# Attention 1 of a small vision tower: q and k projected directly in transposed form, with the weights as the stationary operand

**Profile.** The page is one execution under the profiler, slowest core; times in us unless marked ns, Lnnn a source line. Parts: engine busy times, 40 slices in busy tenths (PEclk is TensorE's granted clock), DMA queues, the critical chain, the costliest instruction groups (busy, mean ns, idle before and its releaser), DMA issues.

```text
span 131.9 us, 2064 instructions; the slowest of 8 cores (129.7 to 131.9 us)
## 1 busy us (share of the span) xinstructions
PE 112.3 (85%) x799; PEld 74.6 (57%) x799; DVE 71.8 (54%) x166; ACT 40.0 (30%) x96; POOL 31.4 (24%) x39
## 2 busy tenths in 40 slices
PE   7985987757989999999999930986888889999990
PEld 7863556516558788944343401975557744447770
DVE  0031382534652942698589999997455524545201
ACT  4000342056502461314589923000035212234100
POOL 2001010100210715960078449520301103000000
PEclk9999999996797555555699999599999999999999
DMA  4999999999999999971000000000000000000000
GB/s 121 198 297 285 346 325 324 339 336 346 344 299 344 363 341 316 340 285 48 0 2 0 0 0 0 0 0 5 0 0 0 5 2 0 0 0 5 0 0 15
DMA packets 3681, 18.56 MB, mean 141 GB/s; under 512 B 428, under 2 KB 1356, under 8 KB 2264
## 3 DMA queue, kind: packets, MB, share of 16 engines
q1 hardware_dynamic: 3672, 18.44, 43.0%
HBM read 18.39 MB, written 0.05 MB: 140 GB/s over the span
## 4 chain that ended last, share of the span: by engine, by line
PE 56%; DMA 15%; DVE 11%; issue 8%; SPq 5%; ACT 3%; DVEq 0%
DMA w_scan<-in_scan 15%; PE PS L976 8%; PE PS L1223 7%; PE PS L1355 6%; PE PS L1332 4%; PE PS L1194 4%; SPq L280 4%; PE PS L1151 3%; PE PS L1150 2%; PE PS L1345 2%; PE PS L1335 2%; PE PS L1177 2%; DVE ssm_ysum L841 2%; PE PS L1125 2%; DVE ssm_state L826 2%
## 5 line engine op out<-in xcount | busy, mean ns | idle before, releaser
L976 PE MATMUL PS<-w_early 128*128 128x128 f32 x92 | 17.7, 329 | 3.0 <-DVE ssm_ymix L880 1.4
L976 PEld LDWEIGHTS PS<-w_early 128*128 128x128 f32 x92 | 14.2, 214 | 6.0 <-DVE ssm_ymix L880 1.6
L1223 PE MATMUL PS<-w_a_qk,moe_hidden 128*128 128x512 f32 x24 | 12.7, 676 | 0.0
L325 POOL TENSOR_TENSOR rstd<-variance_eps,neg_half 64x1 f32<-64x1 f32 x6 | 3.5, 592 | 30.4 <-DVE variance_eps L600 30.4
L378 POOL TENSOR_TENSOR w_a_wo<-w_a_wo,w_m_up 128x1024 f32<-128x1024 f32 x2 | 6.5, 3263 | 10.1 <-DVE w_a_wo L826 10.1
L1355 PE MATMUL PS<-w_m_down,w_m_up 128*64 128x192 f32 x96 | 8.5, 330 | 0.0
L1223 PEld LDWEIGHTS PS<-w_a_qk,moe_hidden 128*128 128x128 f32 x24 | 4.8, 213 | 6.1 <-issue 6.1
L1247 PE MATMUL PS<-w_a_wo,w_early 128*128 128x128 f32 x16 | 3.7, 423 | 5.0 <-POOL w_a_wo L378 5.0
L1355 PEld LDWEIGHTS PS<-w_m_down,w_m_up 128*64 128x64 f32 x96 | 6.6, 137 | 1.3 <-issue 0.5
L1247 PEld LDWEIGHTS PS<-w_a_wo,w_early 128*128 128x128 f32 x16 | 3.5, 331 | 5.8 <-issue 5.8
L371 POOL TENSOR_TENSOR w_a_qk<-w_early,ssm_bt 64x1024 f32<-64x1024 f32 (+1 forms) x3 | 5.7, 1898 | 4.4 <-DVE ssm_bt L779 4.3
(11 more groups left out here) (233 smaller groups left out, 212.0 us busy)
## 6 DMA issues: line engine op xcount, KB each, us to landing
w_m_down<-in_m_down SPq DMA_DIRECT2D x5, 1152.0 KB, 26.6
w_m_up<-in_m_up SPq DMA_DIRECT2D x4, 1152.0 KB, 28.3
w_m_up<-in_m_up SPq DMA_DIRECT2D x1, 1296.0 KB, 16.3
w_a_qk<-in_a_qk SPq DMA_DIRECT2D x1, 1152.0 KB, 9.0
w_attn<-in_attn SPq DMA_DIRECT2D x1, 864.0 KB, 20.4
w_tok_w<-in_tok_w SPq DMA_DIRECT2D x3, 192.0 KB, 4.8
w_a_v<-in_a_v SPq DMA_DIRECT2D x1, 576.0 KB, 10.7
w_a_wo<-in_a_wo SPq DMA_DIRECT2D x1, 576.0 KB, 12.0
```

What stands on the lines that cost most here:

```text
L976: pe.matmul(PS[:, bank, 256:384], operand, operand, start=True, stop=True)
L1223: mm = pe.matmul(PS[:, k + b, :], duT[:, d, c], b_diag.rearrange("p n t -> p (n t)")[:, 512 * b:512 * b + 512], start=True, stop=True)
```

**Starting point.**

- median of 3 runs: 133.18 us (133.16 to 136.06)
- the profiled execution's own time: 133.69 us
- its span, slowest core (core 0): 131.9 us
- spans of the other cores: 129.7 to 130.9 us
- TensorE busy, share of the span: 112.3 us, 85%
- VectorE busy, share of the span: 71.8 us, 54%
- ScalarE busy, share of the span: 40.0 us, 30%
- attention 1, first projection product to the last product of `a1_wo`: 94.66 to 103.63 us

**Computes.**

```python
def _attention(x, Wqkv, Wproj):
    B, T, D = x.shape                      # T = 64 tokens, D = 192
    qkv = (x @ Wqkv).reshape(B, T, 3, H, HD)
    q, k, v = (qkv[:, :, 0], qkv[:, :, 1], qkv[:, :, 2])
    scores = jnp.einsum('bqhd,bkhd->bhqk', q, k) * jnp.float32(HD) ** (-0.5)
    attn = jax.nn.softmax(scores, axis=-1)
    out = jnp.einsum('bhqk,bkhd->bqhd', attn, v).reshape(B, T, D)
    return out @ Wproj
...
x = x + _attention(_layernorm(x, ln1_g, ln1_b), Wqkv, Wproj)
x = x + _moe(_layernorm(x, ln2_g, ln2_b), Wrouter, W1, W2)
```

**Modification.** The weights become the stationary operand and `xT` the moving one (64 columns), so the products leave q and k of a group transposed in PSUM, q in one bank and k in the next. Columns 128 to 191 of the channels are a second product that accumulates, with 64 rows. `qk1`, its two copies and the three transposes go, and the two remaining copies read two banks.

```diff
--- before.py
+++ after.py
@@ -31,6 +31,7 @@
 SOFTMAX_CHUNKS = ((0, 1), (1, 3))
 
 SCORE_BANKS = (0, 6)
+FIRST_QKT_BANKS, OTHER_QKT_BANKS = (4, 5), (2, 3)
 PROB_BANKS = (0, 1, 4)
 Y_BANKS = (5, 6, 0, 1)
 X_BANKS = (0, 2, 3)
@@ -119,7 +120,6 @@
         prob0 = sb("attn0_prob", 3, 2, 64)
         probT0 = sb("attn0_probT", 3, 2, 64)
         attnT0 = sb("attn0_outT", 2, 3, 64)
-        qk1 = sb("attn1_qk", GROUPS, 128)
         qkT1 = sb("attn1_qkT", GROUPS, 128)
         v1 = sb("attn1_v", GROUPS, 2, 32)
         prob1 = sb("attn1_prob", 3, 2, 64)
@@ -204,8 +204,10 @@
         class Attn:
             def __init__(self, n):
                 s = lambda what: sem(f"attn{n}_{what}")
-                self.qk, self.v = s("qk_done"), s("v_done")
-                self.qk_a, self.qk_v = s("qk_copied_by_act"), s("qk_copied_by_dve")
+                self.v = s("v_done")
+                if n == 0:
+                    self.qk = s("qk_done")
+                    self.qk_a, self.qk_v = s("qk_copied_by_act"), s("qk_copied_by_dve")
                 self.v_c = s("v_copied")
                 self.t = s("qk_transposed")
                 self.t_a, self.t_v = s("qkT_copied_by_act"), s("qkT_copied_by_dve")
@@ -553,10 +555,10 @@
             decays(5)
 
 
-            act.wait_ge(A1.qk, 1)
-            copy(qk1[:].rearrange("p g k -> p (g k)")[:, 0:192], PS[:, 0, 0:192]).then_inc(A1.qk_a, 1)
             act.wait_ge(A1.t, 2)
-            copy(qkT1[:, 1:3].rearrange("p g k -> p (g k)"), PS[:, 5, 0:256]).then_inc(A1.t_a, 1)
+            k = OTHER_QKT_BANKS[0]
+            copy(qkT1[:, 1:3].rearrange("p g (s t) -> p s g t", t=TOK),
+                 PS[:, k:k + 2, 0:2 * TOK].rearrange("p s (g t) -> p s g t", t=TOK)).then_inc(A1.t_a, 1)
             exps(A1, prob1, 0.25)
             act.wait_ge(A1.v, 2)
             copy(v1[:].rearrange("p g c k -> p (g c k)").rearrange("p (b x) -> p b x", b=2), PS[:, 2:4, 0:96]).then_inc(A1.v_c, 1)
@@ -901,10 +903,9 @@
             dve.tensor_scalar(x4[lo], h[lo], moments[lo, 3, 0:1], rstd[lo, 3:4], ALU.subtract, ALU.mult).then_inc(s_x4, 1)
 
 
-            dve.wait_ge(A1.qk, 2)
-            dve.tensor_copy(qk1[:].rearrange("p g k -> p (g k)")[:, 192:384], PS[:, 1, 0:192]).then_inc(A1.qk_v, 1)
             dve.wait_ge(A1.t, 1)
-            dve.tensor_copy(qkT1[:, 0], PS[:, 4, 0:128]).then_inc(A1.t_v, 1)
+            k = FIRST_QKT_BANKS[0]
+            dve.tensor_copy(qkT1[:, 0].rearrange("p (s t) -> p s t", t=TOK), PS[:, k:k + 2, 0:TOK]).then_inc(A1.t_v, 1)
             softmax(A1, 1, prob1)
             probT_copy(A1, probT1)
             dve.wait_ge(A1.pv, 1)
@@ -1279,14 +1280,23 @@
 
             ln_transpose(4, (s_h, 6), (s_h, 7))
             pe.wait_ge(loaded["a1_qk"], 16)
-            project(4, 0, W["a1_qk"], 192, A1.qk)
-
-            pe.wait_ge(A1.qk_a, 1)
-            pe.transpose(PS[:, 4, 0:128], qk1[:, 0], ident[:]).then_inc(A1.t, 1)
-            keep_warm(1)
-            pe.wait_ge(A1.qk_v, 1)
-            for g in range(1, GROUPS):
-                mm = pe.transpose(PS[:, 5, (g - 1) * 128:g * 128], qk1[:, g], ident[:])
+
+            qk_weights = lambda s, g: W["a1_qk"][:, s, 0:2].rearrange("p b n -> p (b n)")[:, g * 128:(g + 1) * 128]
+            first = lambda s: PS[:, FIRST_QKT_BANKS[s], 0:TOK]
+            other = lambda s, g: PS[:, OTHER_QKT_BANKS[s], (g - 1) * TOK:g * TOK]
+            for s in range(2):
+                pe.matmul(first(s), qk_weights(s, 0), xT[:, 4, 0], start=True, stop=False)
+            for s in range(2):
+                mm = pe.matmul(first(s), W["a1_qk"][lo, s, 2, 0:128], xT[lo, 4, 1], start=False, stop=True)
+                pe.matmul(other(s, 2), W["a1_qk"][hi, s, 2, 64:192], xT[hi, 4, 1], start=True, stop=False)
+            mm.then_inc(A1.t, 1)
+            for s in range(2):
+                pe.matmul(other(s, 2), qk_weights(s, 2), xT[:, 4, 0], start=False, stop=True)
+            for s in range(2):
+                pe.matmul(other(s, 1), qk_weights(s, 1), xT[:, 4, 0], start=True, stop=False)
+            for s in range(2):
+                pe.matmul(other(s, 1)[lo], W["a1_qk"][lo, s, 2, 128:192], xT[lo, 4, 1], start=False, stop=True)
+                mm = pe.matmul(other(s, 1)[hi], W["a1_qk"][hi, s, 2, 0:64], xT[hi, 4, 1], start=False, stop=True)
             mm.then_inc(A1.t, 1)
 
             for copied, groups, bank in ((A1.t_v, (0,), SCORE_BANKS[0]), (A1.t_a, (1, 2), SCORE_BANKS[1])):
```

**Predicted.** Bound: the chain of waits between engines near attention 1. Its new block, 1.43 + 0.5 + 0.3 + 0.36 + 0.2 = 2.8 us, replaces 2.58, so +0.2 us or a little more: 133.4 us, range 132.7 to 134.3.

**After the run.** Change in run time: +2.0%.

| | before | after |
|---|---|---|
| median | 133.33 us (132.99 to 136.06, 10 runs) | 136.07 us (135.28 to 136.93, 10 runs) |
| ratio, 95% interval | | 1.0196 (1.015 to 1.0241) |
| span of the profiled execution, slowest core | 131.9 us (core 0) | 134.0 us (core 5) |
| spans of all cores | 129.7 to 131.9 us | 129.3 to 134.0 us |
| mean granted TensorE clock, by core | 0.879 to 0.896 | 0.846 to 0.883 |

The kernel is about 2.6 us slower; the interval, 1.5 to 2.4%, leaves open whether that is over 2%. The ratios of this document leave disturbed executions out, the medians don't; where the two differ the ratio counts.

A forecast was written before the change was run, and what follows sets the result against it.

The forecast's parts named there:

- the granted clock is 1.00: Near attention 1, TensorE was taken to run at full clock, so every pass there was costed at it.
- The sum of the block: Attention 1, first new product to ScalarE's copy: 2.8 us against 2.58 before, so +0.2 us.
- the six products with all rows: New attention 1 products with all 128 rows: 12 passes at 0.119 us, 1.43 us, the weight load taken as limit.
- the half-row products: Four new attention 1 products with 64 rows, alternating between row halves and assumed to overlap: 8 x 0.06 = 0.5 us.
- the small ones with the landing of the result: Four quadrant products of the attention 1 block at 0.04 us a pass, 0.3 us, plus 0.2 us until the last result lands.
- changes of rows: Three switches between 128 and 64 rows in the attention 1 block, 0.12 us each, 0.36 us together.
- the hoped-for 0.085 us a pass: Way to a gain: passes with 64 moving columns take 0.085 us, the attention 1 block about 2.0 us, the kernel 132.6.
- a chain that hands on what the block gains or loses: Near attention 1, every tenth of a microsecond saved or lost before the second scores should reach the end undiluted.
- The strongest way to a loss: Attention 1 block: ten products at 0.36 us and 0.4 for the quadrants give 4.0 us, kernel 134.6 us.

**Why the prediction was wrong: the clock was taken as given.**

- **The main cause.** In attention 1 TensorE's granted clock fell from 1.00 to 0.50 (2.4 to 1.2 GHz) on all eight cores in the profile after, and on none in the profile of the kernel before. From 94 to 104 us it was 0.66 to 0.83 on average, against 1.00. Before it fell the engine ran the new products: 128-column weights with only 64 columns moving past them. With the moving side doubled to 128 columns (and ScalarE's copy skipping the spare ones), but the same weights, order and waits, seven of eight cores kept 1.00, and the kernel took 1.0022 (0.9987 to 1.0058) of the time before, where the change took 1.0196 (1.015 to 1.0241). Doing twice the products' work made the kernel about 2.3 us faster. Over all executions a core took more than 132.2 us in 8 of 208 cases before, in 54 of 96 with the change and in 5 of 88 with the doubled moving side.
- **The step that failed.** The prediction wrote "the granted clock is 1.00", a reading of the profile before, and costed everything at it. But that reading belonged to the work that the change removes (products of 192 moving columns, and transposes and a keep-warm product of 128). Replacing it halved the clock for about 7 us on seven cores and 3.4 on the eighth, most of it untouched work: on five cores the fall came inside the block of new products, on three just behind it, up to 3.4 us after its start.
- **The sum of the block was right, and its terms nearly so.** I forecast 2.8 us from the first new product to ScalarE's copy, against 2.58 before. Where the clock fell only behind the block it took 2.71 us, and where it fell at its end 2.73. There the six products with all rows took 0.59 + 1.03 = 1.62 us, the half-row products 0.59, the small ones with the landing of the result 0.52; forecast were 1.43, 0.5 and 0.5, so together they took 0.3 us more, where 0.36 had been put for changes of rows. Passes with all 128 rows came every 0.12 us, and every 0.14 us with twice the moving columns, so the weight loads and not the moving side set most of the pace; the hoped-for 0.085 us a pass did not come. The Trainium skill, "TensorE: Matmul & The Clock Gate", section "LDWEIGHTS (loading the stationary operand)", says that the time of a load goes by the weights' columns. The trace agrees: with 64-column weights and 96 moving columns a pass of the v projection before took (98.57 - 98.09) / 8 = 0.06 us, half as long.

```profile
98.09 0.55 PE L1018 MATMUL PS<-w_attn,xT 128*64 128x96 f32 x8
```

- **More than the block's own tenths reached the end.** The prediction took attention 1 as a chain that hands on what the block gains or loses, and nothing else. On the slowest core the block cost 0.83 us more, 0.15 of it from the products themselves and the rest from the fall inside it; the stretch behind it cost 1.68 us more. There the 12 keep-warm passes of the softmax took 102.99 - 100.23 = 2.76 us at 0.50, and TensorE came to the transposes of the probabilities 1.6 us after VectorE had them ready (102.99 against 100.98 + 0.42 = 101.40). Before, the same filler ended at 98.89 + 1.61 = 100.50 us, ahead of VectorE's 100.27 + 0.44 = 100.71. VectorE's last step on the probabilities, after and before:

```profile
100.98 0.42 DVE L666 TENSOR_TENSOR attn_prob<-attn_prob,row_sum 128x256 f32<-128x256 f32 x1
```

```profile
100.27 0.44 DVE attn_prob L664
```

- **The strongest way to a loss was another one.** The prediction had named slow weight loads, ten products at 0.36 us, and 134.6 us. The block took 2.71 to 3.82 us and never the 4.0 that this needs, the longest where the clock fell early, and the kernel took 136.07.
- **The first explanation was wrong as well.** From the two traces I read the fall as the price of a denser stretch, since TensorE was busier by the records before it (2.71 of 3 us against 2.19). Leaving out the unused products ahead of the projection brought the fall forward to before the new products and cost 137.86 us; filling the gaps of the kernel before left its clock at 1.00 and its time unchanged (0.9997, 0.9946 to 1.0047). The Trainium skill, "TensorE: Matmul & The Clock Gate", section "What's actually happening", says that "the default state is throttled, and activity releases the throttle". The run with less unused work agrees: TensorE was busy 0.63 of 3 us on one core where its clock fell. But a TensorE that was busy nearly all the time by its records lost its clock as well: the change and its version with twice the moving columns have the same products in the same order, and in the 3 us from 94 to 97 TensorE was busy 2.71 us with the narrow ones, where the clock fell, and 2.61 us with the wide ones, where it held.
- **What stays open.** The narrow products lower the clock often, not always: with the filler of the softmax left out (137.95 us), two cores ran them at 1.00 and lost the clock over 4 us later, after waiting in the softmax, so the work around them counts too. Eight of the 14 products also have only 64 rows; no run tells their share from that of the narrow moving side. Four keep-warm products inside the block did not save it (138.06 us; three cores kept the clock, five lost it, four of these before or just as the filler began). Why the clock fell 2.9 us ahead of the block on one core with the wide products is not known; a core of the kernel before also took 136.9 us at a mean clock of 0.825 in one execution, where the others took 129.2 to 131.6.

**What to carry to other kernels.**

A granted clock of 1.00 in a profile belongs to the work that stands there. When a change swaps wide moving operands for narrow ones under wide weights, as here 192 columns for 64, cost the stretch at both clocks, together with the filler and the small products behind it. The busy share did not show the danger here (2.71 of 3 us where the clock fell, 2.61 where it held): compare how many columns move, and try a short product with a wider moving side if the weight load sets its pace anyway; here that took the loss away.

**What the runs showed of the hardware that was not expected.**

- The moving side of a product with 128-column weights can be doubled from 64 to 128 columns for little: the block of 14 products, ten of them with such weights, went from 2.73 to 3.08 us, 0.35 / 28 = 12 ns a pass.
- Products on the two row halves overlap completely: in the profile after, a pass on each half started within 0.01 us of the other, one pair every 0.11 us, which is the pace of a single pass with all rows (0.12 us).
- Once fallen, the clock stayed at 0.50 for about 7 us on seven of the eight cores after the change and for 3.4 on the eighth. It stayed there for 13 to 14 us on five cores when the filler of the softmax was left out, and on five when the filler ahead of the block was. On four cores it was about 10 us when filler had been added inside the block.
- The same narrow products ran at 1.00 from end to end on three cores after the change, where the clock fell 2.9 to 3.4 us after their start: the fall can come behind the work that a change touches.
